# Expert outputs weighted on ScalarE and summed on TensorE, norm arithmetic on GpSimd, in a Mamba and mixture-of-experts kernel

## The edit

Five things, in one diff. `combine` on DVE goes away: ACT scales the gathered rows in place by their weights (`weigh`, four calls of four rows' blocks), PE adds the two of each row into a PSUM bank by two multiplications with the identity (the tile "mix", two per sequence), and DVE adds that bank to x1 (`mixed`, 128x512). `spread` and `newton_step` go from DVE to POOL, with the fused operations split in two and a wait behind each dependent one (`settle`). The "drv" transposes come first among a step's small tiles. The z tiles, the SiLU session and most starts of expert units come a step earlier. Scatters and gathers are put at other steps, mostly two to an even one.

```diff
...
@@ -47,22 +47,34 @@
 
 
 FINISH = {2: ("turn", 0), 3: ("turn", 1), 5: ("out", 0)}
-PREPARE = {0: ("u", 0), 1: ("u", 1), 4: ("z", 0), 5: ("z", 1), 8: ("xdbl", 0), 10: ("dt", 0), 11: ("dt", 1)}
-GATE, SESSION, ROWS_OUT, SOFT, SUM, SKIP, ODD = 1, 7, 10, 12, 13, 13, 14
+PREPARE = {0: ("u", 0), 1: ("u", 1), 3: ("z", 0), 4: ("z", 1), 8: ("xdbl", 0), 10: ("dt", 0), 11: ("dt", 1)}
+GATE, SESSION, ROWS_OUT, SOFT, SUM, SKIP, ODD = 1, 6, 10, 12, 13, 13, 14
 B_TURN, DTU_TURN = 9, 15
 NEXT_TURN = {29: 0, 30: 1, 45: 2, 46: 3}
 ROUTE = {12: ("best", 0), 13: ("comb", 0)}
 ROUTE_TILES = {10: [("x1T", 0), ("x1T", 1)], 11: [("logits", 0)], 13: [("rank", 0)]}
-COMBINE = {44 + 2 * i: i for i in range(BLK)}
+WEIGH = {46: 0, 50: 1, 54: 2, 58: 3}
+MIX = {51: 0, 58: 1}
 NORMS = {
     6: [("stats", -1, 1)], 7: [("spread", -1, "mid")], 8: [("root", -1, "mid"), ("newton", -1, "mid")], 9: [("apply", -1, 1)],
     59: [("stats", 2, 0), ("stats", -2, 2)], 60: [("spread", 0, "ends")], 61: [("root", 0, "ends")],
     62: [("newton", 0, "ends")], 63: [("apply", -2, 2)], 2: [("apply", 1, 0)],
 }
-SCATTER = {15 + i: i for i in range(2 * BLK)}
-GATHER = {41 + i: i for i in range(2 * BLK)}
+
+
+def spread_out(*slots):
+
+    table = {}
+    for j, k in enumerate(slots):
+        table.setdefault(k, []).append(j)
+    assert len(slots) == 2 * BLK
+    return table
+
+
+SCATTER = spread_out(16, 17, 18, 18, 20, 20, 22, 22, 24, 24, 26, 26, 28, 28, 30, 30)
+GATHER = spread_out(41, 42, 42, 44, 44, 46, 46, 48, 50, 50, 52, 52, 54, 54, 56, 56)
 SP_EVENTS = {1: ("store", -3), 12: ("res_load", 0), 52: ("xn_load", 2)}
-UNIT_STARTS = (37, 42, 47, 53, 58, 63, 69, 74, 79, 85, 90, 95)
+UNIT_STARTS = (36, 41, 47, 52, 57, 63, 68, 73, 79, 84, 89, 95)
 AROUND = (32,) + UNIT_STARTS + (100,)
 
 
...
@@ -110,6 +122,8 @@
 
     seg, local = divmod(k, N)
     tiles = []
+    if (k + 1) % N in TURNED:
+        tiles.append(("drv", 0, k + 1, 0))
     if local in FINISH:
         name, i = FINISH[local]
         tiles.append((name, (seg - 1) // NSEG, (seg - 1) % NSEG, i))
...
@@ -120,12 +134,12 @@
         tiles.append(("bT", *following_of(seg), 0))
     if local == DTU_TURN:
         tiles.append(("dT", *following_of(seg), 0))
-    if (k + 1) % N in TURNED:
-        tiles.append(("drv", 0, k + 1, 0))
     if k in NEXT_TURN:
         tiles.append(("xnT", 1, 0, NEXT_TURN[k]))
     for name, i in ROUTE_TILES.get(k, []):
         tiles.append((name, -1, 0, i))
+    if k in MIX:
+        tiles.append(("mix", -2, 0, MIX[k]))
     return tiles + ffn_slot(k, "fold", "g", "h")
 
 
...
@@ -158,10 +172,11 @@
         events.append(("zsilu", *following))
     if local == SOFT:
         events.append(("soft", *following))
+    if k in WEIGH:
+        events.append(("weigh", -2, WEIGH[k]))
     if local == SKIP:
         events.append(("du", *following))
-    if k in GATHER:
-        events.append(("gather", -2, GATHER[k]))
+    events += [("gather", -2, j) for j in GATHER.get(k, [])]
     if (k + 1) % N in PLAIN:
         events.append(("drive1", *at(k + 1)))
     events.append(("product", *at(k - 1)))
...
@@ -180,13 +195,10 @@
         events.append(("rows_store", *following))
     if k in ROUTE:
         events.append((ROUTE[k][0], -1, ROUTE[k][1]))
-    if k in COMBINE:
-        events.append(("combine", -2, COMBINE[k]))
     events += [e for e in NORMS.get(k, []) if e[0] != "root"]
     if k in SP_EVENTS:
         events.append(SP_EVENTS[k])
-    if k in SCATTER:
-        events.append(("scatter", -1, SCATTER[k]))
+    events += [("scatter", -1, j) for j in SCATTER.get(k, [])]
     return events + ffn_slot(k, "xs_load") + ffn_slot(k, "tile_load") + ffn_slot(k, "y_store")
 
 
...
@@ -436,8 +449,8 @@
         last_ready, product_ready, summed, gated = sem("last_ready"), sem("product_ready"), sem("summed"), sem("gated")
         x1_ready, gap_ready, ratio_ready, comb_ready = (
             sem(n) for n in ("x1_ready", "gap_ready", "ratio_ready", "comb_ready"))
-        chosen_ready, slots_ready, scattered, combined = (
-            sem(n) for n in ("chosen_ready", "slots_ready", "scattered", "combined"))
+        chosen_ready, slots_ready, scattered, weighed, settled = (
+            sem(n) for n in ("chosen_ready", "slots_ready", "scattered", "weighed", "settled"))
         gathered = [sem(f"gathered_{i}") for i in range(BLK)]
         xs_loaded = [sem(f"xs_loaded_{i}") for i in range(RING)]
         w_loaded = [sem(f"w_loaded_{i}") for i in range(W_RING + ROWS)]
...
@@ -733,6 +746,12 @@
                     for j in range(BLK):
                         mm = pe.matmul(bank[:, j * E:(j + 1) * E], x1T[:, j * P:(j + 1) * P], wg[:],
                                        start=True, stop=True)
+                elif name == "mix":
+                    pe.wait_ge(weighed, 4 * q + 2 * (i + 1))
+                    claim()
+                    for c in range(2):
+                        mm = pe.matmul(bank, ident[:], y_back[:, c * BLK + i * CB:c * BLK + (i + 1) * CB, :].rearrange(
+                            "p i d -> p (i d)"), start=(c == 0), stop=(c == 1))
                 elif name == "rank":
                     pe.wait_ge(chosen_ready, q + 1)
                     claim()
...
@@ -964,6 +983,15 @@
                         ins = act.activation(xsT[:, (s + 1) % 2, 0:n],
                                              bank[:, 2 * P:(2 + n) * P].rearrange("p (i t) -> p i t", i=n), ACT.Copy)
                     ins.then_inc(left, 1)
+
+            def weigh(q, part):
+
+                for i in (2 * part, 2 * part + 1):
+                    act.wait_ge(gathered[i], 16 * 2 * (q + 1))
+                    for c, w in enumerate((weight1, weight2)):
+                        ins = act.activation(y_back[:, c * BLK + i, :], y_back[:, c * BLK + i, :], ACT.Copy,
+                                             scale=w[:, q % 2, i:i + 1])
+                ins.then_inc(weighed, 1)
 
             def bias_parts():
 
...
@@ -1066,6 +1097,51 @@
                 pool.wait_ge(uc_ready, q * NSEG + s + 1)
                 wait(pool, drive1_ready, (q * NSEG + s - 1) * len(PLAIN))
                 pool.tensor_tensor(dtu1[:, s % 2, :], dt[:, s % 2, 1, :], uc[:, 1, :], ALU.mult).then_inc(dtu_ready, 1)
+
...
+            def settle(ins):
+
+                steps_done[0] += 1
+                ins.then_inc(settled, 1)
+                pool.wait_ge(settled, steps_done[0])
+
+            def spread(b, group):
+
+                g, at = live(b, group)
+                if group == "mid":
+                    pool.wait_ge(stats_ready, STATS_NO[b - 1, 1] + 1)
+                    wait(pool, x1_ready, b - 1)
+                else:
+                    ends = ends_of(b)
+                    pool.wait_ge(stats_ready, STATS_NO[b + (2, 0, -2)[ends[-1]], ends[-1]] + 1)
+                    wait(pool, xn_ready, min(b + 2, B))
+                    wait(pool, rows_ready, b - 2)
+                st, v, apt = stats[g][:, at], var[g][:, at], apart[g][:, at]
+                pool.tensor_tensor(mean[g][:, at], st[:, :, 1], st[:, :, 4], ALU.add)
+                pool.tensor_tensor(apt, st[:, :, 1], st[:, :, 4], ALU.subtract)
+                settle(pool.tensor_tensor(v, st[:, :, 2], st[:, :, 5], ALU.add))
+                pool.tensor_scalar(v, v, 1.0 / D, EPS, ALU.mult, ALU.add)
+                settle(pool.tensor_tensor(apt, apt, apt, ALU.mult))
+                settle(pool.tensor_scalar(apt, apt, 0.25, None, ALU.mult))
+                pool.tensor_tensor(v, v, apt, ALU.add).then_inc(var_ready, 1)
+
+            def newton_step(b, group):
+
+                pool.wait_ge(root_ready, NORM_NO[b, group] + 1)
+                g, at = live(b, group)
+                n, r = newton[g][:, at], rstd[g][:, at]
+                settle(pool.tensor_tensor(n, var[g][:, at], r, ALU.mult))
+                settle(pool.tensor_tensor(n, n, r, ALU.mult))
+                settle(pool.tensor_scalar(n, n, -0.5, 1.5, ALU.mult, ALU.add))
+                settle(pool.tensor_tensor(r, n, r, ALU.mult))
+                settle(pool.tensor_tensor(n, mean[g][:, at], r, ALU.mult))
+                pool.tensor_scalar(shift[g][:, at], n, -0.5, None, ALU.mult).then_inc(newton_ready, 1)
 
             def scatter(q, j):
 
...
@@ -1137,49 +1217,13 @@
                 elif which == 1:
                     left_wait(dve, b, ("out", -1, NSEG - 1, 0))
                 else:
-                    dve.wait_ge(combined, q + 1)
+                    for i in range(2):
+                        bank_wait(dve, TILE_AT["mix", q, i])
                 src = (xn[:], res[:], x1[:, q % 2])[which]
                 g, first = ((1, 0), (0, 0), (1, BLK))[which]
                 for i in range(BLK):
                     ins = dve.bn_stats(stats[g][:, first + i, :], src[:, i, :])
                 ins.then_inc(stats_ready, 1)
-
...
@@ -1252,20 +1296,16 @@
                     hidden(nth, q, tile[2])
                 elif tile[0] == "out":
                     residual(nth, q, tile[2])
```

(37 more changed lines are left out.)

## What the kernel has to compute

```python
def _layernorm(x, axis=-1, eps=1e-05):
    m = jnp.mean(x, axis=axis, keepdims=True)
    v = jnp.var(x, axis=axis, keepdims=True)
    return (x - m) / jnp.sqrt(v + eps)
...
            def step(h, ins):
                dA_t, dBu_t, C_t = ins
                h = dA_t * h + dBu_t
                y = jnp.einsum('bdn,bn->bd', h, C_t)
                return (h, y)
...
        xn = (x - mu) * jax.lax.rsqrt(var + 1e-05) * gamma + beta
        out_fwd = _mamba(xn, ...)
        out_bwd = _mamba(xn[:, ::-1, :], ...)[:, ::-1, :]
        return res + out_fwd + out_bwd
...
        top_vals, top_idx = jax.lax.top_k(gate_logits, TOP_K)
        w = jax.nn.softmax(top_vals, axis=-1)
...
        h = jnp.einsum('td,edh->eth', xf, W0) + b0[:, None, :]
        g = jax.nn.silu(jnp.einsum('td,edh->eth', xf, W1) + b1[:, None, :])
        y = jnp.einsum('eth,ehd->etd', h * g, W2) + b2[:, None, :]
        out = jnp.einsum('te,etd->td', combine.reshape(n * s, NUM_EXPERTS), y)
...
    x = _layernorm(x + _L0_attn_ref(...), axis=-1)
    x = _layernorm(x + _L0_ffn_ref(...), axis=-1)
```

## Baseline

| what | value |
|---|---|
| time, median of 3 runs | 2693.05 us (2684.78 to 2696.55) |
| the profiled execution: time, span | 2682.0 us, 2680.2 us |
| PE busy | 2154.3 us, 80% of the span |
| DVE busy | 2106.9 us, 79% |
| ACT busy | 1920.1 us, 72% |
| POOL busy | 1930.9 us, 72% |
| granted TensorE clock, mean | 0.886 of full speed |

### Its profile

One profiled execution on the slowest core, in us unless ns is written; L12 is line 12 of the kernel. 1 busy time (PEld: TensorE's weight loads), 2 busy tenths in 40 slices (PEclk: granted clock), 3 DMA queues, 4 the chain that ended last, 5 costly groups with the idle time before them and its releaser, 6 DMA issues. The chain is left out here.

```text
span 2680.2 us, 41415 instructions
## 1 busy us (share of the span) xinstructions
PE 2154.3 (80%) x12842; PEld 1617.8 (60%) x12842; DVE 2106.9 (79%) x2869; ACT 1920.1 (72%) x3510; POOL 1930.9 (72%) x1134
## 2 busy tenths in 40 slices
PE   4777667888888888887888788887888888877994
PEld 2555455666666666665665666665666666666773
DVE  3899997679778887798778988789977898789222
ACT  4878665877877777877687787777887787776442
POOL 2989779766878668776788758886597877887222
PEclk8888777888988889898898899988898898988997
DMA  4444335655565655655556655665556565565683
GB/s 143 150 149 162 117 127 179 192 186 183 179 203 177 196 165 182 198 197 161 186 186 191 191 182 178 201 206 168 178 186 200 173 214 175 191 197 174 180 245 94
DMA packets 325644, 478.42 MB, mean 178 GB/s; under 512 B 32024, under 2 KB 207408, under 8 KB 325424
## 3 DMA queue, kind: packets, MB, share of 16 engines
q1 hardware_dynamic: 317232, 458.97, 53.7%
q0 software_dynamic: 8192, 16.79, 2.0%
HBM read 445.82 MB, written 29.83 MB: 177 GB/s over the span
## 5 line engine op out<-in xcount | busy, mean ns | idle before, releaser
L1054 POOL TENSOR_TENSOR state<-state,rows_bc 128x1024 f32<-128x1024 f32 x512 | 1207.6, 2360 | 361.9 <-DVE last L1221 221.1
L641 PE MATMUL y_acc<-ident,state 128*128 128x128 f32 x4096 | 603.7, 296 | 113.3 <-POOL state L1054 113.2
L641 PEld LDWEIGHTS y_acc<-ident,state 128*128 128x128 f32 x4096 | 523.6, 155 | 144.8 <-POOL state L1054 136.3
L1213 DVE TENSOR_TENSOR_SCAN state<-decay,last,drive 128x512 f32<-128x512 f32 x400 | 497.5, 1272 | 59.6 <-DVE drive L1190 31.7
L1213 DVE TENSOR_TENSOR_SCAN state<-decay,drive 128x512 f32<-128x512 f32 x400 | 474.5, 1213 | 43.7 <-ACT decay L822 33.1
L774 PE MATMUL scratch<-xsT,w 128*128 128x128 f32 x2704 | 441.0, 312 | 0.0
L774 PEld LDWEIGHTS scratch<-xsT,w 128*128 128x128 f32 x2704 | 370.7, 213 | 92.3 <-issue 92.3
L1043 POOL TENSOR_TENSOR drive<-dtu,rows_bc 128x512 f32<-128x512 f32 x288 | 367.4, 1276 | 81.9 <-DMA rows_bc<-bc_rows 61.3
L810 ACT ACTIVATE decay<-dt,a_neg 128x512 f32<-128x512 f32 x512 | 364.8, 714 | 8.6 <-POOL dt L1061 7.1
L1190 DVE TENSOR_TENSOR drive<-dtu,rows_bc 128x512 f32<-128x512 f32 x512 | 348.6, 681 | 3.6 <-DMA rows_bc<-bc_rows 0.6
L955 ACT ACTIVATE g_act<-scratch 128x512 f32<-128x512 f32 x184 | 109.8, 597 | 247.9 <-PE scratch L774 239.7
(11 more groups left out here) (148 smaller groups left out, 3130.7 us busy)
## 6 DMA issues: line engine op xcount, KB each, us to landing
rows_bc<-bc_rows SPq DMA_DIRECT2D x512, 512.0 KB, 4.4
w<-in_W SPq DMA_DIRECT2D x522, 256.0 KB
xs<-x_sorted SPq DMA_DIRECT2D x184, 64.0 KB, 3.6
y_sorted<-ys SPq DMA_DIRECT2D x88, 128.0 KB
rows_bc<-in_W SPq DMA_DIRECT2D x30, 256.0 KB
xn<-in_x SPq DMA_DIRECT2D x8, 512.0 KB, 5.9
res<-in_x SPq DMA_DIRECT2D x8, 512.0 KB, 7.8
out<-x SPq DMA_DIRECT2D x8, 512.0 KB, 5.4
```

Source lines behind the costliest of these rows:

```text
L641: mm = pe.matmul(y_acc[:, i, h * P:(h + 1) * P], state[:, k % 4, h, i * P:(i + 1) * P], ident[:], start=False, stop=(n == N - 1), is_trans ...
L1054: pool.tensor_tensor(state[:, k % 4], state[:, k % 4], rows_bc[:, row(q, k), 1:2, :].to_broadcast([P, NH, CH]), ALU.mult).then_inc(product ...
L1213: dve.tensor_tensor_scan(state[:, k % 4, h, :], decay, drive, last[:, n, h:h + 1] if s % NC else 0.0, ALU.mult, ALU.add).then_inc(scan_rea ...
```

## Expected

No engine alone was the limit; DVE had the longest steps. Terms summed to near 300 us, but PE, packed from 83% to 87 or 88%, allowed 115 us: forecast 2580 us, range 2495 to 2670.

## Timing with the edit

The kernel now needs 1.4% less time.

The kernel after the change takes 2657.11 us (median of 4 runs, 2646.46 to 2659.07) against 2691.49 us before (4 runs, three of which gave the 2693.05 us above; 2684.78 to 2696.55): ratio 0.9862, 95% interval 0.9816 to 0.9908, so 1.4% or some 35 us faster. The profiled execution took 2659.06 us with a span of 2657.2 us.

A forecast was written before the change was run, and what follows sets the result against it.

The forecast's parts named there:

- the sum: Whole kernel: DVE relief, work added on ACT, POOL and PE, and a shorter DVE wait; near 300 us in full.
- what DVE loses: Expert additions and norms on DVE: 203 us plus an estimated 75 us go, some 11 us come; about 265 us leave.
- what the other engines gain: ACT's scalings 50 us, POOL's 260 small operations 50 us plus waits, PE's 32 multiplications perhaps 20 us.
- the transposes put first: Drive transposes: a DVE wait of 170.6 us gets shorter by a fifth, about 35 us.
- the counter-case: Norms on POOL: waits delay products feeding PE; 260 us at 1 us each, time about 2760 us; chance of slower 0.09.
- The packing term: Steady stretches: PE packed from 83% to 87 or 88%, 280 us become about 266; 5% of some 2300 us, 115 us.
- 142 us that the prediction counted for that line: First addition of `combine` on DVE: 108.1 us busy and 33.5 us idle ahead of it, counted as leaving DVE.
- 75 us for the second addition and the other eight norm operations: Rest of the work leaving DVE, estimated at half the mean of the two Newton operations.
- Nearly all from steady stretches: Where DVE's relief falls: nearly all of about 265 us leaves the steady stretches, some 2300 us of the run.
- the chain of waits on POOL: Norms on POOL: in order, it waits for ACT's roots and its own results, products behind; about 2760 us, slower 0.09.

## Afterwards

### Why the direction was right and the gain a third of the forecast

The forecast was 2580 us, a gain of some 113 us; measured were 2657.11 us, 35 us less than before. That lies inside the stated range of 2495 to 2670 us, with the gain a third of the forecast. The main cause: the change has two parts that gain and one that loses. Moving the expert sum and the norms off DVE, with everything else as before, gave 72 us (2.7%). Starting the SiLU session, its z tiles and most expert units a step sooner takes 45 us back: with only those slots put back, the changed kernel ran in 2615.93 us, 3.1% under before instead of 1.4%, with intervals apart. These 45 us are more than half of the 78 us or so that the forecast was off; the rest is a gain that was sized too large.

**The step that failed: the sum left the earlier slots out.** It priced what DVE loses, what the other engines gain and the transposes put first; the earlier session and starts appear in no term and not in the counter-case. On engines that work in order they are no free choice. With the starts of the four expert units that share no SiLU session put back, the kernel gained 24 us on the changed one; with the session, its z tiles and its four units put back as well, a further 21 us. One of the places is seen in the trace: a SiLU with its two table loads (3.6 us on ACT) came to stand ahead of the copy of the router's logits, and DVE's wait there went from 18.8 to 47.5 us over the run. Putting that one unit back brought the wait to 25.5 us, but moved the time by only 4 us, less than the measurement can tell. The 45 us are shown by the runs, but not traced to single waits.

**The packing term was sized 1.6 times too large.** The prediction let PE go from 83% to 87 or 88% of a stretch, 115 us, against 72 us for the two DVE parts. With these alone PE did reach 86.9%, as these windows of 1200 us show, but it had stood at 83.9% there, not 83.0%, so the iterations became 3.5% shorter, not 5%. Before:

```profile
1000.00:2200.00 1200.00, 1006.57 (x6131) 759.49 (x6129) 1007.36 (x1306) 917.97 (x1664) 924.08 (x538) 0.90 0.59 188
```

With the expert sum and the norms moved and nothing else:

```profile
1000.00:2200.00 1200.00, 1042.21 (x6268) 778.81 (x6267) 919.92 (x1245) 956.45 (x1771) 959.61 (x648) 0.90 0.61 192
```

And with the whole change, where PE reached 85.6%:

```profile
1000.00:2200.00 1200.00, 1027.05 (x6204) 763.23 (x6205) 896.38 (x1202) 943.62 (x1754) 943.53 (x642) 0.92 0.59 190
```

A stretch of 280 us was read as if it were the whole; from 83.9% to the same 87 or 88% would have been 4.1% of 2300 us, some 95 us. The 87 or 88% was itself a guess that no row gave. That the two DVE parts came near it is no proof that PE sets the limit there; no run tested that.

**DVE's time was read as work where much of it was a hold.** The first expert addition took 1689 ns on the mean, the second, of one size, 352. Of the 64 first additions the 48 that met arithmetic of POOL took 774 to 3495 ns and ended 0.15 to 0.16 us after the last POOL operation that they overlapped; the 16 that met none took 341 to 396 ns. The Trainium skill, page "SBUF — State Buffer", section "Who interferes with whom", says that a VectorE instruction with two SBUF inputs contends with a GpSimd instruction that reads SBUF; this trace agrees. Of the 142 us that the prediction counted for that line, moving the expert sum alone gave 36 us. That the hold is the reason is argued, not shown: the first Newton operation of the norms was held as well (152 to 168 ns where POOL had nothing in hand, up to 2323 ns beside POOL's product, the long ones ending 0.02 to 0.03 us after it), and moving the norms alone gave 59 us of the 119 us that they were busy on DVE. Together the two gave 72 us, not 95: in the profiled iterations the last quarter got 6.8 and 5.2 us shorter by each alone, and 7.0 us by both. The prediction's 75 us for the second addition and the other eight norm operations, "at half those two operations' mean", are some 104 us by that rule, and the rows gave 105; as the forecast went by the packing of PE, this slip moved nothing.

**"Nearly all from steady stretches" was too coarse.** An iteration has four segments of 16 steps, and the DVE time left mainly the first and the last. The second, where POOL issues most of the scatters, had POOL busy 66.5 of 71.9 us in one iteration before, and its mean length was 72.6 us before and 72.9 us after. But a full engine was not the whole limit there: with POOL's product by C cut short in the changed kernel, POOL had 4.3 us less to do in that segment, and it became 0.8 us shorter on the mean.

**Right were the prices on the other engines.** POOL's 260 small operations took 0.20 to 0.24 us each, 55 us together against an estimate of 50; the chain of waits on POOL was named as the strongest way to a slower kernel. After the change POOL did wait 76.2 us in all at its head for DVE's statistics and 19.0 us for ACT's roots, yet moving the norms alone gave 59 us, the best single part. ACT's scalings took 393 ns each as taken from the rows. PE's additions took 36.4 us, not the 20 that no row gave; each shows as two instructions.

**Putting the drive transposes first** among a step's small tiles halved the wait it was aimed at (170.6 to 79.8 us). But DVE's next wait for PE, at the expert product `hg`, grew from 118.3 to 276.8 us. The same shows in the two kernels that differ only by these transposes and by the paired scatters and gathers: one wait fell from 227.8 to 77.4 us, the other rose from 163.9 to 301.9 us, and the times (2618.98 and 2615.93 us, ratios 0.9733 and 0.9694) cannot be told apart. Nothing is shown for the 35 us put on the transposes, on which the forecast, cut by the packing, did not rest.

### What to carry to other kernels

In a pipeline of in-order engines price each retimed slot as a change of its own: what now stands ahead of what, on each engine, and who waits for the thing behind. Before taking an engine's busy time as a gain, compare one instruction's duration with its twin's and with the engine beside it, and cut the iteration into its stages. A busy share alone does not tell what relief is worth: here DVE was busy 96% of the last stage of an iteration and 80% of the first, and both stages got shorter when the norms left DVE (by 5.2 and 4.6 us on the mean), while POOL was busy 92% of the second, and taking 4.3 us off it there made that stage 0.8 us shorter. Where one wait shrinks, look for the one that grew.

### What the runs showed of the hardware

A DVE operation that waits for POOL can be passed over by POOL's next operation: in the kernel before, an expert addition of 3.42 us began 0.36 us into a POOL operation of 1.30 us, and ended only 0.17 us behind POOL's next one of 2.37 us. Of the 48 such additions that met arithmetic of POOL, 18 overlapped two POOL operations and took 2.98 to 3.50 us, and 30 overlapped one and took 0.77 to 2.38 us. An identical DVE operation right behind it, while POOL issued a gather, took 0.35 us. The first operation of the norms' Newton step took 1001 ns on the mean on DVE and 207 ns on POOL.
